# Squares of Q and K: squared at eviction, joined by VectorE, summed for both heads by one product

## The diff under test

ScalarE squares each R and P tile as it evicts it from its bank (one more activation in each eviction, two squares buffers of each kind). VectorE adds the squares of R and P right after the turn ("join"). One product of the sum with a matrix of two 64x64 blocks of ones sums both heads, so there are 6 such products and 6 maxima in a group in place of 12 and 12. The product of a pair stands three steps behind its turn, first in the projections of that step: turns stand at steps 6, 12, 19, 25, 32 and 38, and the products at 9, 15, 22, 28, 35 and 41. They have a bank of their own; `es` has one buffer. The columns of the weights are ordered so that the halves of a P tile change places. In the first stage the V weights are loaded and converted ahead of written rows, TensorE awaits its weights by parts of 512 columns, and squares, rows and maxima are put in another order.

```diff
-NORM_STEP = [25, 28, 31, 35, 41, 42, 45, 46, 50, 51, 55, 58]
...
-        steps[min(63, int(64 * done / total))].append(item)
+        step = min(63, int(64 * done / total))
+        steps[step].append(item)
         done += w
-    for j in range(12):
-        steps[NORM_STEP[j]].append(("norm", j))
+        if item[0] == "turn":
+            steps[step + 3].insert(0, ("norm", item[1]))
...
     def norm_tensor(self, e, p, j):
-        e.wait_ge(self.s_sq, 6 * p + j // 2 + 1)
...
+        e.wait_ge(self.s_jn, 6 * p + j + 1)
+        if p:
+            e.wait_ge(self.s_nr, 6 * p + j)
+        elif j >= 2:
+            e.wait_ge(self.s_nr, j - 1)
+        e.matmul(self.nbank(p, j)[:, :], self.halves[:, :], self.sqr[j % 2][:, :], start=True, stop=True
+                 ).then_inc(self.s_nm, 1)
...
+    def join_vector(self, e, p, r):
+        kind, t = TURNS[p][r]
+        e.wait_ge(self.s_ev, self.evicted(p, (kind[0] + "P", t)))
+        e.tensor_add(self.sqr[r % 2][:, :], self.sqr[r % 2][:, :], self.sqp[r % 2][:, :]).then_inc(self.s_jn, 1)
...
                     if what[0] == "turn":
                         self.turn_vector(e, g + 1, what[1])
+                        self.join_vector(e, g + 1, what[1])
                     if what[0] == "norm":
                         self.norm_vector(e, g + 1, what[1])
...
         elif kind[1] == "R":
             r = 6 * p + TURNS[p].index((kind, t))
             if r >= 2:
+                e.wait_ge(self.s_nm, r - 1)
                 e.wait_ge(self.s_sw, r - 1)
                 e.wait_ge(self.s_ta, r - 1)
+            e.activation(self.sqr[r % 2][:, :], src[:, :], AF.Square)
             e.activation(self.rraw[r % 2][:, :], src[:, :], AF.Copy).then_inc(self.s_ev, 1)
         else:
...
+            e.activation(self.sqp[r % 2][:, :], src[:, :], AF.Square)
...
-        e.activation(self.sqb[:, :], src, AF.Square).then_inc(self.s_sq, 1)
...
@@ sync, first stage
+        for q in range(16, 24):
+            self.load_wpart(e, q)
         for n in (2, 3):
             self.store_y(e, n)
-        for q in range(16, 20):
-            self.load_wpart(e, q)
...
@@ proj_tensor
+        if p == 0 and (kind, t) in (("QR", 0), ("KR", 0), ("V", 0)) and c % 2 == 0:
+            e.wait_ge(self.s_wc, 8 * "QKV".index(kind[0]) + c // 2 + 1)
```

More of the change, by code:

```diff
@@ L42 @@
 TURNS = [[t for t in ts if t[0][1:] == "R"] for ts in TILES]
-SQUARES = [("Q", 0, 0), ("Q", 1, 0), ("K", 0, 0), ("K", 1, 0), ("K", 0, 1), ("K", 1, 1)]
-SQUARE_STEP = [20, 29, 39, 43, 47, 52]
-NORM_STEP = [25, 28, 31, 35, 41, 42, 45, 46, 50, 51, 55, 58]
-NORM_TURN = [False] * 4 + [True, False] * 3 + [True, True]
 DEN_STEP = [5] * 7 + [7]
@@ L105 @@
 ROWS = [2, 3, 4, 0, 1, 5, 6, 7]
+BY_SCALAR, BY_POOL = (4, 6, 8, 9), (1, 3, 5, 8)
 NORMALISED = [(1, 0), (2, 0), (3, 0), (4, 1), (0, 2), (0, 3), (5, 0), (6, 0)]
@@ L146, in __init__ @@
         self.usc = at("usc_sb", [128, NI], F32, c + 256)
-        self.ones_bb = at("ones_bb", [128, 128], BF16, c + 512)
+        self.halves = at("halves", [128, 128], BF16, c + 512)
         self.rstd = at("rstd_sb", [128, NT], F32, c + 2816)
@@ L165, in __init__ @@
         self.nm = at("nm", [128, NT], F32, c + 5504)
-        self.mx = at("mx", [128, 2, 6], F32, c + 5568)
-        self.qm = at("qm", [128, 2], F32, c + 5632)
-        self.km = at("km", [128, 2], F32, c + 5664)
+        self.mx = at("mx", [128, 6], F32, c + 5568)
+        self.qm = at("qm", [128, 1], F32, c + 5632)
+        self.km = at("km", [128, 1], F32, c + 5664)
         self.biasc = [at(f"biasc{i}", [128, 2], F32, c + 5696 + 32 * i) for i in range(2)]
@@ L184, in __init__ @@
         self.tsum = at("tsum", [128, 2048], F32, 194304)
-        self.es = [at(f"es{i}", [128, 512], F32, 202496 + 2048 * i) for i in range(2)]
-        self.rb = at("rb", [128, 512], F32, 206592)
+        self.es = at("es", [128, 512], F32, 202496)
+        self.rb = at("rb", [128, 512], F32, 204544)
         self.rraw = [at(f"rraw{i}", [128, 512], BF16, 208640 + 1024 * i) for i in range(2)]
@@ L189, in __init__ @@
         self.rs = at("rs", [128, 512], F32, 214784)
-        self.sqb = at("sqb", [128, 1024], BF16, 216832)
+        self.sqr = [at(f"sqr{i}", [128, 512], BF16, 216832 + 1024 * i) for i in range(2)]
+        self.sqp = [at(f"sqp{i}", [128, 512], BF16, 206592 + 1024 * i) for i in range(2)]
         self.ctx = [at(f"ctx{i}", [128, 2 * 1024], BF16, 218880 + 4096 * i) for i in range(2)]
@@ L266, in __init__ @@
         self.s_ro = sem("s_ro")
-        self.s_sq = sem("s_sq")
+        self.s_jn = sem("s_jn")
         self.s_nm = sem("s_nm")
@@ L322, in evicted @@
         return 28 * p + PLACE[p][tile] + 1
-    def turned(self, p, tile):
-        return 6 * p + TURNS[p].index(tile) + 1
     def sync(self, e):
@@ L358, in sync @@
         self.load_x(e, 11)
+        for q in range(16, 24):
+            self.load_wpart(e, q)
         for n in (2, 3):
             self.store_y(e, n)
-        for q in range(16, 20):
-            self.load_wpart(e, q)
         e.wait_ge(self.s_y, 6)
         self.load_x(e, 12)
-        for q in range(20, 24):
-            self.load_wpart(e, q)
         for n in (4, 5):
@@ L558, in first_tensor @@
         e.wait_ge(self.s_const[2], 16)
-        e.wait_ge(self.s_vconst, 4)
         self.chunks_tensor(e, 0, range(ND))
         self.ready_tensor(e, 0)
-        e.wait_ge(self.s_wc, 8)
         self.pair_tensor(e, "Q", 0)
@@ L568, in first_tensor @@
         self.pair_tensor(e, "Q", 1)
-        e.wait_ge(self.s_wc, 16)
+        self.norm_tensor(e, 0, 0)
         self.pair_tensor(e, "K", 0)
+        self.norm_tensor(e, 0, 1)
         self.pair_tensor(e, "K", 1)
[L572 to L579, removed]
+        for t in range(4):
+            self.values_tensor(e, t)
         for c in range(ND):
@@ L583, in first_tensor @@
             self.values_tensor(e, 4 + c // 4, c % 4)
-            if c in (3, 11, 15):
-                self.norm_tensor(e, 0, {3: 3, 11: 4, 15: 5}[c])
         self.ready_tensor(e, 2)
+        self.norm_tensor(e, 0, 2)
         self.pair_tensor(e, "K", 2)
-        self.norm_tensor(e, 0, 6)
         for c in range(ND):
@@ L592, in first_tensor @@
             self.values_tensor(e, 8 + c // 4, c % 4)
-            if c == 3:
-                self.norm_tensor(e, 0, 7)
+            if c == 7:
+                self.norm_tensor(e, 0, 3)
         self.ready_tensor(e, 3)
         self.pair_tensor(e, "K", 3)
[L597 to L603, removed]
+        for t in (12, 13, 14):
+            self.values_tensor(e, t)
+        self.norm_tensor(e, 0, 4)
         self.values_tensor(e, 15)
+        self.norm_tensor(e, 0, 5)
     def chunks_tensor(self, e, k, cs):
         if cs[0] == 0:
-            e.wait_ge(self.s_xha, 4 + 2 * k)
-            e.wait_ge(self.s_xhp, 1 + 2 * k)
+            e.wait_ge(self.s_xha, BY_SCALAR[k])
+            e.wait_ge(self.s_xhp, BY_POOL[k])
         for c in cs:
@@ L653, in norm_tensor @@
     def norm_tensor(self, e, p, j):
-        e.wait_ge(self.s_sq, 6 * p + j // 2 + 1)
[L655 to L670, removed]
+        if p == 0 and j == 0:
+            e.wait_ge(self.s_vconst, 5)
+        e.wait_ge(self.s_jn, 6 * p + j + 1)
[5 more added lines that the diff above has]
+                 ).then_inc(self.s_nm, 1)
     def nbank(self, p, j):
-        return self.pm2 if (NORM_TURN[j] if p else j in (9, 11)) else self.pmi
+        return self.pmi if p == 0 and j % 2 else self.pm2
     def attn_tensor(self, e):
@@ L728, in den_tensor @@
             e.wait_ge(self.s_rc, u)
[L730 to L736, removed]
+        else:
+            e.wait_ge(self.s_nr, 6)
+        e.matmul(self.pmi[:, :], self.ones_f[:, :], self.es[:, :], start=True, stop=True).then_inc(self.s_dn, 1)
     def early_tensor(self, e, k, h):
@@ L848, in vector @@
     def vector(self, e):
-        for dst, val in ((self.ones_bb, 1.0), (self.ones_f, 1.0), (self.eps_c, EPS),
+        for dst, val in ((self.halves, 0.0), (self.ones_f, 1.0), (self.eps_c, EPS),
                          (self.eps2_c, EPS * EPS)):
             e.memset(dst[:, :], val).then_inc(self.s_vconst, 1)
+        e.wait_ge(self.s_vconst, 4)
+        for h in (0, 64):
+            m = e.memset(self.halves[h:h + 64, h:h + 64], 1.0)
+        m.then_inc(self.s_vconst, 1)
         self.first_vector(e)
@@ L868, in first_vector @@
         self.turn_vector(e, 0, 0)
+        self.join_vector(e, 0, 0)
         self.stats_vector(e, 8)
         self.stats_vector(e, 9)
+        self.norm_vector(e, 0, 0)
         self.turn_vector(e, 0, 1)
+        self.join_vector(e, 0, 1)
         self.stats_vector(e, 10)
+        self.norm_vector(e, 0, 1)
         self.turn_vector(e, 0, 2)
+        self.join_vector(e, 0, 2)
         self.stats_vector(e, 11)
         self.turn_vector(e, 0, 3)
-        self.norm_vector(e, 0, 0)
+        self.join_vector(e, 0, 3)
         self.stats_vector(e, 12)
-        self.norm_vector(e, 0, 1)
+        self.odd_vector(e, 2, (1, 3, 5, 7))
         self.stats_vector(e, 13)
```

(90 more changed lines are left out.)

## The computation

```python
qkv = jnp.einsum('bsd,df->bsf', Xn, W_in)
Q, K, V = jnp.split(qkv, 3, axis=-1)          # 16 heads of 128
Q, K = (_rope(Q), _rope(K))                   # a rotation of channels 0..63
scores = jnp.einsum('bhqd,bhkd->bhqk', Q, K) / jnp.sqrt(jnp.float32(Dh))
probs = jax.nn.softmax(scores, axis=-1)
ctx = jnp.einsum('bhqk,bhkd->bhqd', probs, V)
```

## The kernel as it stood

| what | value |
|---|---|
| time, median of 3 (lowest to highest) | 2260.58 us (2257.49 to 2262.36) |
| profiled execution: its time, its span on the slowest core | 2260.74 us, 2259.2 us |
| spans of the 8 cores | 2249.1 to 2259.2 us |
| busy share of the span: TensorE, VectorE, ScalarE, GpSimd | 97%, 68%, 40%, 33% |
| one group, 260 to 363 us: TensorE and VectorE busy | 102.73 us and 80.43 us of 103 |
| first stage: TensorE's longest wait on converted weights before the V tiles | 4.5 us |
| first stage: TensorE's longest wait before a product of squares | 4.1 us |

### One profiled run, no edit

One profiled execution on the slowest core, in us unless ns is written; L12 is line 12 of the kernel. 1 busy time (PEld: TensorE's weight loads), 2 busy tenths in 40 slices (PEclk: granted clock), 3 DMA queues, 4 the chain that ended last, 5 costly groups with the idle time before them and its releaser, 6 DMA issues.

```text
span 2259.2 us, 34877 instructions; the slowest of 8 cores (2249.1 to 2259.2 us)
## 1 busy us (share of the span) xinstructions
PE 2195.2 (97%) x11168; PEld 1105.4 (49%) x11168; DVE 1530.8 (68%) x1667; ACT 901.7 (40%) x1468; POOL 754.5 (33%) x515
## 2 busy tenths in 40 slices
PE   4789999999999999999999999999999999999999
PEld 3564655556564646444444444444444444444444
DVE  6747786877778687835889889889889713222322
ACT  5446566656566666513443443443443400000000
POOL 3433445353535410002454454454454410000000
PEclk9999999999999999999999999999999999999999
DMA  9731524244242405472222222323323383535341
GB/s 283 240 110 45 163 67 139 86 121 115 78 131 62 146 18 180 100 207 85 92 77 94 93 76 94 103 94 111 122 94 112 112 258 124 173 99 167 107 157 54
DMA packets 109278, 270.31 MB, mean 120 GB/s; under 512 B 27312, under 2 KB 35632, under 8 KB 94256
## 3 DMA queue, kind: packets, MB, share of 16 engines
q1 hardware_dynamic: 90672, 234.54, 32.8%
q10 hardware_dynamic: 18432, 33.56, 5.3%
HBM read 223.49 MB, written 39.85 MB: 117 GB/s over the span
## 4 chain that ended last, share of the span: by engine, by line
PE 86%; DVE 5%; DMA 4%; issue 2%; SPq 1%; POOL 1%; ACT 1%; POOLq 0%; DVEq 0%; ACTq 0%
PE bank L800 34%; PE bank L828 17%; PE bank L647 10%; PE bank L642 9%; PE bank L686 4%; PE bank L721 4%; PE bank L782 4%; DMA wf<-wip 3%; PE bank L735 1%; DVE tsum L992 1%; DMA wr<-dwp 1%; SPq L543 1%; PE bank L669 1%; DVE rb L1007 1%; DVE tsum L995 1%
## 5 line engine op out<-in xcount | busy, mean ns | idle before, releaser
L800 PE MATMUL bank<-bc,wc 128*128 128x512 bf16 x3584 | 773.7, 379 | 0.0
L800 PEld LDWEIGHTS bank<-bc,wc 128*128 128x128 bf16 x3584 | 350.7, 98 | 422.9
L1291 ACT ACTIVATE ebig<-bank,biasc 128x512 bf16<-128x512 f32 x512 | 350.6, 686 | 269.6 <-PE bank L686 265.4
L647 PE MATMUL bank<-xn,wbf 128*128 128x512 bf16 x1536 | 378.6, 380 | 5.6 <-POOL wbf L1481 3.0
L642 PE MATMUL bank<-wbf,xn 128*128 128x256 bf16 x2048 | 262.9, 275 | 4.5 <-POOL wbf L1481 4.5
L1481 POOL CAST wbf<-wf 128x512 bf16<-128x512 f32 x192 | 212.7, 1131 | 146.3 <-DMA wf<-wip 99.9
L647 PEld LDWEIGHTS bank<-xn,wbf 128*128 128x128 bf16 x1536 | 150.3, 98 | 192.4 <-issue 16.0
L642 PEld LDWEIGHTS bank<-wbf,xn 128*128 128x128 bf16 x2048 | 201.9, 99 | 70.2 <-issue 7.6
L828 PE MATMUL bank<-wc,hres 128*128 128x512 bf16 x1024 | 221.7, 379 | 0.0
L1059 DVE TENSOR_SCALAR wc<-wr 128x4096 bf16<-128x4096 bf16 x32 | 39.5, 1233 | 261.6 <-PE bank L828 247.9
L828 PE MATMUL bank<-wc,hback 128*128 128x512 bf16 x896 | 200.1, 381 | 3.7 <-DVE wc L1059 3.7
(11 more groups left out here) (100 smaller groups left out, 2454.3 us busy)
## 6 DMA issues: line engine op xcount, KB each, us to landing
wf<-wip SPq DMA_DIRECT2D x192, 256.0 KB, 3.5
wr<-gbp SPq DMA_DIRECT2D x32, 1024.0 KB, 4.9
wr<-ubp SPq DMA_DIRECT2D x32, 1024.0 KB, 5.7
wr<-dwp SPq DMA_DIRECT2D x32, 1024.0 KB, 5.0
xt<-xb SPq DMA_DIRECT2D x16, 1024.0 KB, 10.5
wf<-wop SPq DMA_DIRECT2D x64, 256.0 KB, 4.2
wobs<-wst SPq DMA_DIRECT2D x64, 128.0 KB, 3.2
wob<-wobs SPq DMA_DIRECT2D x4, 2048.0 KB, 10.0
```

The lines of the kernel that those rows point to most:

```text
L647: m = e.matmul(self.pj[n % 2][:, :], self.wbf[0 if kind[0] == "Q" else 1][:, c * 256 + half:c * 256 + half + 128], self.xn2[t][:, c * 512: ...
L800: m = e.matmul(self.bank[n % 8][:, :], self.wc[j % 2][:, w * 1024 + c * 128:w * 1024 + (c + 1) * 128], self.bc[b][:, c, :], start=(c == 0) ...
L1291: e.activation(self.ebig[:, kb * 512:kb * 512 + 512], self.psc[n % 2][:, :], AF.Exp, bias=self.biasc[g % 2][:, hh:hh + 1], scale=SCALE).th ...
```

## Forecast, written ahead of the run

TensorE was taken to bound the groups, busy 102.73 of 103 us. From 2260.6 us, less 9 (products) and 7 (first stage), plus 94 (stops for joins) and 14 (clock), came 2352.6 us; range 2315 to 2390.

## Measured

Run time went up by 5.5%.

The changed kernel takes 2377.88 us, median of 4 runs (2373.39 to 2401.38), beside 2259.03 us of the kernel before in the same runs. The ratio is 1.0548 with a 95% interval of 1.046 to 1.0636: slower by 5.5%, some 120 us. The profiled execution took 2401.38 us and is the longest of the four; its slowest core, core 3, spans 2399.6 us, its fastest, core 1, 2347.1 us. In each of the four executions some cores had a mean granted clock of 0.96 to 0.97 beside 0.98 to 0.99 on the others, and one of these slower cores set the time, while the others needed 2338 to 2361 us. Lines of the page of that execution; the last two are the busy tenths of TensorE and its granted clock in 40 slices of 60 us.

The account below looks back on a forecast made before the run.

Parts of the forecast that it names:

- The stops by step: In the groups TensorE stops for joins at six steps: 14 us a group, 10 in the first, 94 us in all.
- That VectorE's order makes the joins late: In VectorE's list the join stands behind the turn, at step 9 also behind step 6's reciprocal: product about 4 us late.
- The gains: Six fewer products of squares in each of seven groups give back 9 us; first-stage waits give back 7 us.
- The load of VectorE: VectorE's own load hardly changes, with six joins in place of six maxima.
- The clock, mis-sized: After half of 28 long stops TensorE's granted clock falls, at 1.7 us each less what overlaps: 14 us more.
- The other side that the prediction named: If VectorE ends turn and join within three steps everywhere, only the gains stay: 2244 us; chance of faster 0.05.

## Review

### Why the prediction was right

It forecast 2352 us (2315 to 2390) and a slower kernel; 2377.88 us were measured. The main cause is the one that it named: in each group TensorE reaches the products of squares three steps of 1.51 us behind a turn, and VectorE, which works its list in order, has the join ready up to 3.3 us later than that. In the changed kernel TensorE waited 70.7 to 81.7 us for joins, depending on the core. With the products seven steps behind the turns, and everything else as changed, no wait for a join was left in the groups and the kernel took 2244.88 us, 133 us less.

That the sum came so near is partly luck. On core 1 the stops cost 81.4 us where 94 were forecast, and the clock 25 to 29 us where 14 were; the two errors all but cancel, and the span of this core grew by 88 us (2259.2 to 2347.1), where 92 were forecast. The time is that of the slowest core, and what put it above the forecast was not in the forecast: in the profiled execution six cores had long stretches at a granted clock of 0.81 and needed 2375 to 2400 us, while the two without them needed 2347 and 2352 us. Of the other three executions only mean clocks are known; they show the same pattern.

- **The stops by step.** Forecast for steps 9, 15, 22, 28, 35 and 41 of a group: 4, 1, 0, 2, 3.5 and 4 us (together 14.5, taken as 14). Measured in one group: 3.25, 1.21, 0, 1.49, 3.06 and 3.29 us. The places were right, and the sum of 94 us was 12 to 23 us too high. Before the change the last two sums of a turn took 2.26 us; in the changed kernel they took 1.39 us and the join 0.42 us instead of 0.6, so the chain behind the reciprocal was about 1 us shorter. The 2.26 us were no property of the turn: in the kernel before the second sum took 1.56 us beside a GpSimd product that had begun 0.20 us ahead of it, and in the changed kernel no GpSimd product met it there and it took 0.69 us.
- **That VectorE's order makes the joins late.** Shown: with turn and join ahead of the sums and the reciprocal, still at three steps, the waits were 15.5 us and the time 2262.37 us.
- **The gains.** Forecast: 9 us for 42 products less and 7 us in the first stage. The kernel with the products seven steps behind the turns shows them bare: 2264.37 - 2244.88 = 19.5 us. They are split otherwise than forecast: on core 3 the groups gave 13.0 us (785.4 to 772.3 us) and the first stage 3.2 us. The first stage differs by core; in the changed kernel it ended 7.4 us earlier on cores 1 and 3, and at the same time on core 7.
- **The load of VectorE.** Forecast hardly to change. Its busy time went from 1530.8 to 1515.9 us. ScalarE, of whose longer evictions the prediction said nothing, went from 901.7 to 908.5 us. Neither cost time: the same evictions, joins and maxima stand in the kernel of 2244.88 us.
- **The clock, mis-sized.** Forecast: half of 28 long stops bring the clock down, at 1.7 us less an overlap each, 14 us in all. There were 20 stops of over 3 us on core 1, not 28; 13 of them brought the lower level, 16 of 20 on core 0, and each such stretch lost about 2 us. On core 1 the groups grew by 98.3 us; less 81.4 us of stops, and with some 12 us of gains added back, 29 us are left for the clock, and the trace shows 25 to 29.
- **The clock, not foreseen.** On core 3 the same sum leaves 54 us (117.9 - 76.0 + 12): 27 us at most of short falls like those of core 1, and 29 us from a stretch at 0.81 between 587 and 749 us. Another 30 us were lost after the groups, where 161 us at 0.81 fell into the feed-forward stage. With that, core 3 made the profiled execution the longest of the four. What brings this level stays open.

The other side that the prediction named, 2244 us if VectorE ended turn and join in time everywhere, came true with seven steps: 16 us of gain were forecast, 19.5 us measured.

### What to carry to other kernels

A product that waits for another engine has to stand behind everything that this engine has in its list up to the value, not only behind the time that the value itself takes: here 3.36 us of reciprocal, 0.69 of scaling, 2.8 of turn and 0.42 of join, 7.3 us together, against some 4.7 us of distance. Read from the timeline when the producer ends and when the consumer is due, at each place in the period, since the distance that is enough at step 22 lacks 3 us at steps 9, 35 and 41. Where TensorE is the bound, moving the consumer back (free as long as its buffers allow) or the producer ahead in its list costs nothing in instructions. Stops of about 3 us cost more than themselves, by the clock: on core 1 25 to 29 us beside 81 us of stops.

### What the runs showed of the hardware that was not expected

A third clock level. Besides the two levels of 1.2 and 2.4 GHz the profiled execution of the changed kernel had long stretches at a granted clock of about 0.81, each on two cores at once: cores 6 and 7 from 35 to 405 us, cores 2 and 3 from 587 to 749 us and from 1986 to 2147 us, cores 4 and 5 from 2180 us almost to their end. The last two lie in the feed-forward stage, where nothing was changed. The level held through dense work and through several stops; five projections took 1.49 us, between the 1.24 us at 2.4 GHz and the 2.34 us at 1.2 GHz. Busy time of core 1 and of core 3 from 600 to 700 us (length, PE, PEld, DVE, ACT, POOL, PEclk, DMA, GB/s):

```profile
600.00:700.00 100.00, 91.25 (x493) 48.75 (x491) 65.25 (x63) 57.89 (x97) 31.37 (x32) 0.98 0.26 75
```

```profile
600.00:700.00 100.00, 95.96 (x412) 45.36 (x410) 58.63 (x56) 51.00 (x84) 25.47 (x27) 0.80 0.22 60
```

A short instruction of VectorE can triple beside GpSimd: the join, a sum of two tiles of 128x512 in bf16, took 0.42 us, and 1.27 us where a GpSimd product of 1.36 us had begun 0.37 us before it, ending 0.28 us after that product. With the products of squares four steps behind the turns, 13 of the 42 joins in the groups on core 3 met such a product and took 1.27 us; the other 29 took 0.42 to 0.43 us. The Trainium skill, page "SBUF — State Buffer", section "SBUF: two separate sides", says that a VectorE operation with two inputs in SBUF and a GpSimd operation that reads SBUF share a pair of ports, which goes to whichever starts first for its whole instruction. The 0.28 us agree with that in kind, as if the join had run for the most part after the product; it is less than the 0.42 us that a join takes alone, so the fit is rough.
